# A graph layer's edge sum and a state-space branch put into one block of instructions

## The chip, the core and the metric

One core of a Trainium2 chip runs the whole network in one launch. The metric is the device time of that launch in microseconds (us). The engines are PE (TensorE), DVE (VectorE), ACT (ScalarE) and POOL (GpSimd); SP only issues DMAs. Each engine runs its own queue of instructions in program order and waits at semaphores for the others.

## What is computed

3125 nodes with 256 features, and 53,125 edges sorted by target. Two layers; the second one's graph part has a local and a global side:

```
# layer 2, graph part; x: rows after layer 1, z = norm(x)
proj   = (z @ gat_w.T).reshape(n, 4, 64)
e      = leaky_relu(s_src[src] + s_tgt[tgt], 0.2)          # per edge and head
attn   = exp(e - max) / segment_sum(exp(e - max), tgt)
agg    = segment_sum(proj[src] * attn, tgt)                # edge sum
h_local = norm(elu(agg + z + gat_b))

perm   = argsort(deg + deg_noise); xs = z[perm]            # state-space branch
xc, zz = split(xs @ in_proj_w.T)
xc     = silu(sum_k shift(xc, 3 - k) * conv_w[:, k] + conv_b)   # 4 taps
dbc    = xc @ x_proj_w.T ; dt = softplus(dbc[:, :16] @ dt_proj_w.T + dt_b)
h      = exp(dt * A) * h + dt * xc * B_t                   # scan along the rows, 16 states
y      = ((sum_states h * C_t) + xc * D) * silu(zz) @ out_proj_w.T
h_attn = norm(z + y[inv])
gate   = sigmoid(h_local @ wl.T + h_attn @ wg.T)
h      = gate * h_local + (1 - gate) * h_attn              # then ff, norm, 8 experts
```

The local and the global side both start from z and meet in the gate.

## The kernel before

Rows are padded to 3200, 25 tiles of 128. Edges lie as 128 partitions by 416 columns, in 52 groups of 8 columns. The program is a list of stages; each is a block in which every engine has its own instructions, and each ends with a barrier of all engines. So the order of stages sets the order of work, and within a block the order is each engine's program and its semaphores.

`program` runs: the first graph layer (`first_layer_stage`, then nodes), the slice layer (norm, assign, attention, mix), the second graph layer (`later_layer_stage`), its nodes (`nodes("g1", ...)`, which on SP also stores x and z in DRAM), elu with the spreading of z rows to their rank (`spread_rows_stage`, 25 indirect writes on POOL), then the branch: `sequence_stage` (transposes, in_proj on PE, convolution as 8 operations per chunk of 400 columns on DVE, silu on ACT), `x_proj_stage` (x_proj, dt_proj, softplus with a series for small values, on DVE, ACT and POOL), `scan_stage`, `out_proj_stage`; then the collecting of rows, norms, gate and feed-forward, and the experts.

**The edge sum** (class `Sum`, used by both graph layers). POOL's `fetch` gathers, for each column, 128 rows of 264 numbers from a table in DRAM into a ring of slots (`got`, 6 groups deep in the first layer, 4 in the second; L538). DVE's `find(g, n)` has five small steps per group (L578 to L587) that make scores and running maxima; it is done for group g+2 between the adds of group g, at columns 1 to 5. ACT's `power` exponentiates (L543), and `weigh` scales each gathered row into one of four PSUM banks, four instructions per column (L553). DVE's `add` scales the carry (L599) and adds column after column (L613). SP stores each group (L526). At the end `cross_vector` and `cross_pe` carry sums over partitions into `carried`. Ahead of the sum the stage norms rows, projects them, stores the table, and places target scores by edge (`Scores.place`, 25 indirect writes on POOL, L476).

**The scan** (`scan_stage`). 4 spans of 800 rows, 16 states, 2 halves of the channels: 128 units. Per unit: ACT makes the decay in PSUM (L1688), POOL multiplies the input by a B row into `feed` (L1700), DVE scans (L1719) and multiplies by a C row into `seen` (L1728), PE adds `seen` up in PSUM through an identity (L1762). DVE issues scan(i+1) ahead of see(i). SP broadcasts the B and C rows from DRAM into 4 slots.

Of the kernel before, what the change touches and what calls it, by code (L numbers as in the profile page):

```python
# [14 lines left out]
P = 128  # L15
NODES, DIM = 3125, 256
# [17 lines left out]
TAPS, RANK, STATES = 4, 16, 16  # L34
EXPERTS = 8
# [229 lines left out]
class NormTable:  # L265
# [4 lines left out]
    def __init__(self, st, C, D, X, XN, W, a_src, a_dst, esd, banks, loaded):  # L270
# [3 lines left out]
        self.slots = TILES if XN is not None else 8  # L274
# [136 lines left out]
class Counts:  # L411


    HOTS = 8

    def __init__(self, st, C, name, hist, iota, loaded, hot=None):
        self.C, self.hist, self.iota, self.loaded, self.name, self.st = C, hist, iota, loaded, name, st
        self.lo, self.hi = st.sb(f"{name}_lo", [P, STREAM], I32), st.sb(f"{name}_hi", [P, STREAM], I32)
        self.lo16, self.hi16 = st.sb(f"{name}_lo16", [P, STREAM], BF16), st.sb(f"{name}_hi16", [P, STREAM], BF16)
        self.hot_lo = st.sb(f"{name}_hot_lo", [P, self.HOTS, GROUP, P], BF16) if hot is None else hot.hot_lo  # L420
        self.hot_hi = st.sb(f"{name}_hot_hi", [P, self.HOTS, GROUP, TILES], BF16) if hot is None else hot.hot_hi
        self.prepared, self.hots, self.used = (st.sem(f"{name}_{n}") for n in ("prepared", "hots", "used"))
# [74 lines left out]
class Sum:  # L497


    LANES, RUNS, TOPS = 4, 2, 4  # L500

    def __init__(self, st, C, D, ed, banks, ring):
        self.C, self.D, self.ed, self.RING, self.st = C, D, ed, ring, st
# [5 lines left out]
        self.wide, self.masked, self.masked_t = (st.sb(n, [P, HEADS, P]) for n in ("wide", "masked", "masked_t"))  # L509
# [21 lines left out]

    def fetch(self, pool, g):
        slot = g % self.RING
        if g >= self.RING:
            pool.wait_ge(self.weighs, (g - self.RING + 1) * GROUP)
        for u in range(GROUP):
            col = g * GROUP + u
            pool.indirect_dma_start(self.got[:, slot, u, :], None, self.D["table"],  # L538
                                    bass.IndirectOffsetOnAxis(self.C["src_idx"][:, col:col + 1], 0)).then_inc(self.arrived[slot].sem, 16)
# [5 lines left out]
    def weigh(self, act, g):  # L545
        act.wait_ge(self.exped, g + 1)
        for u in range(GROUP):
            col = g * GROUP + u
            if col >= self.LANES:
                act.wait_ge(self.adds, col - self.LANES + 1)  # L550
            for h in range(HEADS):
                cells = slice(h * (HD + 1), (h + 1) * (HD + 1))
                ins = act.activation(self.lanes[col % self.LANES][:, cells], self.got[:, g % self.RING, u, cells], ACT.Copy, scale=self.weight[:, g % 2, h, u + 1:u + 2])  # L553
            ins.then_inc(self.weighs, 1)
            if u == 3 and g + 1 < GROUPS:
                self.power(act, g + 1)
            if u == 4:
                if g >= self.RUNS:
                    act.wait_ge(self.stored[g % self.RUNS], 16 * (g // self.RUNS))
                act.activation(self.run[:, g % self.RUNS, :, HSUM:HROW], self.top[:, g % self.TOPS, :, 1:].rearrange("p h j -> p j h"), ACT.Copy).then_inc(self.topped, 1)  # L560
# [33 lines left out]

    def add(self, v, g):
        heads = lambda a: a.rearrange("p (h d) -> p h d", h=HEADS)
        v.wait_ge(self.exped, g + 1)
        v.wait_ge(self.adds, g * GROUP)
        v.tensor_tensor(heads(self.scaled[:]), heads(self.run[:, (g - 1) % self.RUNS, GROUP - 1, 0:HSUM]),  # L599
                        self.weight[:, g % 2, :, 0].unsqueeze(2).to_broadcast([P, HEADS, HD + 1]), ALU.mult).then_inc(self.scales, 1)  # L600
        if g >= self.RUNS:
# [1786 lines left out]
```

## Time and profile before

| | us |
|---|---|
| median of 3 runs | 3267.02 (3262.6 to 3271.73) |
| profiled execution | 3268.63 |
| its span | 3266.9 |
| busy: PE / DVE / ACT / POOL | 1414.5 / 1827.7 / 1414.5 / 1247.9 |

The span is taken from the first to the last instruction of the profiled execution. Busy times are summed over the whole span and say nothing of which engine sets the pace in a stage. That is read stage by stage: which engine is full there, and which wait ends last. The chain of waits that the page prints only reaches back over the experts, since a barrier stands before them.

### The profile page before, as it was taken

Reading aid. Unit: us, or ns where it says so; the run is one execution under the profiler, and the core shown is the slowest. Engines: PE = TensorE matmul, PEld = TensorE weight load, DVE = VectorE, ACT = ScalarE, POOL = GpSimd, SP = SyncE. Lnnn points to the kernel's source line nnn. Section 1 sums busy time; section 2 is a strip of 40 time slices with the busy share of each in tenths; the row PEclk is TensorE's granted clock in tenths of the full one; section 3 lists DMA queues with packets and bytes.
Section 4 is the critical chain, followed back from the end, with each engine's and each line's share of the span. In section 5 each row is a group of like instructions: output and inputs, shape, how many; then the busy total and the mean of one; then the engine's idle time right before and its main releaser. Section 6 shows DMA issues by size and latency. Waiting matters only on the chain. (4 is left out here: it accounts for less than half of the span.)

```text
span 3266.9 us, 26133 instructions
## 1 busy us (share of the span) xinstructions
PE 1414.5 (43%) x5643; PEld 871.5 (27%) x5643; DVE 1827.7 (56%) x3690; ACT 1414.5 (43%) x4597; POOL 1247.9 (38%) x1182
## 2 busy tenths in 40 slices
PE   4200000026976000000105315555628829999998
PEld 4100000014745000000103102222314515555556
DVE  8787677867734344444474689999553271111111
ACT  2098888822202577787612313333224412222223
POOL 2767777630003777777432336555220000000000
PEclk8555555557968555555557659999959969999999
DMA  4256766520002566666532014444250110000000
GB/s 130 66 195 231 239 220 215 196 68 8 0 15 66 177 211 215 214 214 213 181 116 94 6 56 141 136 136 134 86 180 0 39 43 4 3 7 7 6 7 7
DMA packets 143516, 349.82 MB, mean 107 GB/s; under 512 B 33782, under 2 KB 82421, under 8 KB 129910
## 3 DMA queue, kind: packets, MB, share of 16 engines
q1 hardware_dynamic: 96982, 222.49, 19.3%
q0 software_dynamic: 46400, 125.94, 13.4%
q14 instruction: 98, 0.80, 0.1%
q8 instruction: 36, 0.59, 0.1%
HBM read 207.21 MB, written 141.13 MB: 107 GB/s over the span
## 5 line engine op out<-in xcount | busy, mean ns | idle before, releaser
L538 POOL DMA_INDIRECT first_got<-table_d,src_idx x416 | 401.4, 965 | 197.5 <-issue 120.3
L553 ACT ACTIVATE later_bank<-later_got,later_weight 128x65 f32<-128x65 f32 x1664 | 405.2, 298 | 109.8 <-DVE later_run L613 109.7
L538 POOL DMA_INDIRECT later_got<-table_d,src_idx x416 | 399.3, 960 | 126.8 <-issue 125.6
L553 ACT ACTIVATE first_bank<-first_got,first_weight 128x65 f32<-128x65 f32 x1664 | 405.6, 299 | 72.7 <-DVE first_run L613 72.5
L2147 ACT ACTIVATE experts_h<-experts_p,experts_shift,experts_scale 128x512 f32<-128x512 f32 (+1 forms) x224 | 151.7, 727 | 355.8 <-PE experts_p L2093 235.3
L2198 DVE SCALAR_TENSOR_TENSOR X<-experts_y_ps,experts_share,X 128x256 f32 (+1 forms) x200 | 83.5, 478 | 391.1 <-PE experts_y_ps L2110 391.1
L2071 POOL COPY experts_xt<-HLT 128x512 f32 (+2 forms) x14 | 7.5, 568 | 735.2 <-DVEq L2204 460.6
L1700 POOL TENSOR_TENSOR scan_feed<-RAW,scan_rows 128x800 f32<-128x800 f32 x128 | 223.0, 1743 | 165.0 <-DVE scan_seen L1728 157.4
L1762 PE MATMUL scan_y_ps<-scan_seen,ident 128*128 128x400 f32 x512 | 206.7, 528 | 161.8 <-DVE scan_seen L1728 161.8
L641 PE MATMUL later_bank<-ident,later_wide 128*128 128x128 f32 x8 | 2.1, 441 | 560.3 <-DVEq L620 560.3
L613 DVE SCALAR_TENSOR_TENSOR first_run<-first_run,same_prev,first_bank 128x260 f32<-128x260 f32 x364 | 173.7, 477 | 41.8 <-ACT first_bank L553 39.5
L2110 PE MATMUL experts_y_ps<-expert_wo,experts_h 128*128 128x256 f32 x800 | 187.4, 387 | 12.9 <-DVEq L2201 12.9
L613 DVE SCALAR_TENSOR_TENSOR later_run<-later_run,same_prev,later_bank 128x260 f32<-128x260 f32 x364 | 173.4, 476 | 32.6 <-ACT later_bank L553 30.4
L1719 DVE TENSOR_TENSOR_SCAN scan_state<-scan_decay,scan_end,scan_feed 128x800 f32<-128x800 f32 x96 | 180.7, 1882 | 19.3 <-ACT scan_decay L1688 18.3
L2093 PE MATMUL experts_p<-experts_xt,expert_w 128*128 128x512 f32 (+1 forms) x448 | 185.3, 557 | 12.5 <-ACT experts_h L2147 12.5
L2102 PE MATMUL experts_p<-experts_h,expert_w 128*128 128x512 f32 (+1 forms) x448 | 181.2, 547 | 0.2 <-ACT experts_h L2147 0.2
L2110 PEld LDWEIGHTS experts_y_ps<-expert_wo,experts_h 128*128 128x128 f32 x800 | 154.4, 194 | 54.9 <-issue 35.6
L1762 PEld LDWEIGHTS scan_y_ps<-scan_seen,ident 128*128 128x128 f32 x512 | 88.3, 191 | 280.1 <-DVE scan_seen L1728 240.5
L578 DVE TENSOR_TENSOR later_score<-later_got,later_ed 128x32 f32<-128x32 f32 x52 | 11.1, 214 | 254.9 <-DMA later_got<-table_d,src_idx 254.9
L641 PE MATMUL first_bank<-ident,first_wide 128*128 128x128 f32 x8 | 2.1, 441 | 347.1 <-DVEq L620 347.1
L641 PEld LDWEIGHTS later_bank<-ident,later_wide 128*128 128x128 f32 x8 | 1.8, 328 | 560.7 <-DVEq L620 560.7
L1688 ACT ACTIVATE scan_decay<-DT,scan_a 128x800 f32<-128x800 f32 x128 | 117.5, 918 | 62.9 <-DVE scan_state L1719 62.9
(427 smaller groups left out, 3312.0 us busy)
## 6 DMA issues: line engine op xcount, KB each, us to landing
sums_d<-first_run SPq DMA_DIRECT2D x52, 1056.0 KB, 4.5
sums_d<-later_run SPq DMA_DIRECT2D x52, 1056.0 KB, 4.8
scan_rows<-bc_d SPq DMA_DIRECT2D x128, 400.0 KB, 4.3
first_got<-table_d,src_idx POOLq DMA_INDIRECT x416, 3.0
later_got<-table_d,src_idx POOLq DMA_INDIRECT x416, 2.9
expert_w<-in_L_ffn_W SPq DMA_DIRECT2D x2, 2048.0 KB
table_d<-first_out_rows SPq DMA_DIRECT2D x25, 132.0 KB, 1.7
table_d<-later_out_rows SPq DMA_DIRECT2D x25, 132.0 KB, 1.8
```

What stands on the lines that cost most here:

```text
L538: pool.indirect_dma_start(self.got[:, slot, u, :], None, self.D["table"], bass.IndirectOffsetOnAxis(self.C["src_idx"][:, col:col + 1], 0)) ...
L553: ins = act.activation(self.lanes[col % self.LANES][:, cells], self.got[:, g % self.RING, u, cells], ACT.Copy, scale=self.weight[:, g % 2, ...
L613: v.scalar_tensor_tensor(self.run[:, g % self.RUNS, u, 0:HSUM], self.run[:, g % self.RUNS, u - 1, 0:HSUM] if u else self.scaled[:], self.C ...
L1688: act.activation(decay[m][:, 0:SPAN], DT[:, m, cols(span)], ACT.Exp, scale=a[:, m, s:s + 1]).then_inc(decays, 1)
L1700: pool.tensor_tensor(feed[:, m, :], U[:, m, cols(span)], rows[:, n % SLOTS, 0, :], ALU.mult).then_inc(feeds, 1)
L1719: v.tensor_tensor_scan(state[:, m, :], decay[m][:, 0:SPAN], feed[:, m, :], start, ALU.mult, ALU.add).then_inc(scans, 1)
L1762: ins = pe.matmul(y_ps[m][c][:, 0:CHUNK], C["ident"][:], seen[:, m, c * CHUNK:(c + 1) * CHUNK], start=False, stop=s == STATES - 1)
L2093: ins = pe.matmul(p1[m][:, 0:n], w1[:, e, k, m * P:(m + 1) * P], xt[:, slot, k, 0:n], start=(k == 0), stop=(k == KT - 1))
L2102: ins = pe.matmul(p2[m][:, 0:n], w2[:, e, k, m * P:(m + 1) * P], h1[:, e % 2, k, 0:n], start=(k == 0), stop=(k == KT - 1))
L2110: ins = pe.matmul(y_ps[t // 2][:, t % 2, :], h2[:, e % 2, k, t * P:(t + 1) * P], wo[:, e, k, :], start=(k == 0), stop=(k == KT - 1))
L2147: ins = act.activation(h[:, e % 2, m, 0:n], ps[m][:, 0:n], ACT.Relu, bias=shift[:, layer, col], scale=scale[:, layer, col])
L2198: ins = v.scalar_tensor_tensor(row, y_ps[t // 2][:, t % 2, :], share[:, slot, t, e:e + 1], row, ALU.mult, ALU.add)
```

## The change

`later_layer_stage` is split in two. `later_begin_stage` does the norm, the table, the placing and spreading of target scores. It also stores x and z, and spreads the z rows to their rank on POOL, ahead of `place`. `later_streams_stage` holds the edge sum and the whole branch. `spread_rows_stage`, `sequence_stage`, `x_proj_stage`, `scan_stage` and `out_proj_stage` are gone; the class `Mamba` has their work as a generator per engine. Each `yield` ends a step, and `Side.after(col)` runs as many steps as `pace` allows after column `col` of the edge sum: 64 steps (8 per span) over columns 0 to 143, then 224 units over columns 144 to 415.

- Spans have 512 rows: 6 full ones and one of 128. A unit is one state and one half of the channels of a span; `feed`, `state` and `seen` have 4 slots each.
- The convolution is folded into the weights: `fold` is in_proj times a tap, and PE makes 4 taps x 2 products per half, 16 of 512 columns per span, from transposed rows kept with a history of 3.
- XC, GATE, DT and U of a span go to DRAM and come back for the scan (4 x 512 KB per span).
- POOL runs its steps 19 columns behind its gathers, ACT two columns ahead of its own column.
- In the edge sum, `shares[g]` columns of a group are weighed by ACT; the rest are multiplied by DVE in one instruction (`own`). The share is 4 of 8 in groups 0 to 17 and in the last group, else 8. There are three PSUM banks instead of four in the second layer. The last group's `find` comes after the adds of the group before.
- First layer: 7 ring slots instead of 6, 6 groups fetched ahead of `place` as before; one-hot slots 5 instead of 8, four normed rows in flight instead of eight; the last group is shared 4 and 4.
- `nodes` for the second layer no longer stores x and z; it loads z back (`reload`), and the last sum waits for it. `elu_stage` stands alone.

```diff
 class Sum:
+    def fetch_one(self, pool, col):
+        g, u = divmod(col, GROUP)
+        slot = g % self.RING
+        if g >= self.RING and u == 0:
+            pool.wait_ge(self.weighs, self.act_before[g - self.RING + 1])
+            if self.owns_before[g - self.RING + 1]:
+                pool.wait_ge(self.selves, self.owns_before[g - self.RING + 1])
...
+    def add_one(self, v, col):
+            if share < GROUP:
+                v.tensor_tensor(self.own[:, 0:GROUP - share, :].rearrange("p u (h d) -> p u h d", h=HEADS),
...
+        if 1 <= u < 6 and g + 2 < GROUPS - 1:
+            self.step.wait()
+            self.find(v, g + 2, u - 1)
...
+class Side:
+    def after(self, col):
+        while self.n < self.pace(col - self.lag):
+            self.n += 1
+            next(self.steps, None)
...
+class Mamba:
+    def gpsimd(self, pool):
...
+            if m == 0:
+                pool.wait_ge(self.b_in[n % self.SLOTS], 16 * (n // self.SLOTS + 1))
+            if i >= self.DEEP:
+                pool.wait_ge(self.scans, i - self.DEEP + 1)
+            pool.tensor_tensor(self.feed[:, i % self.DEEP, 0:W], self.U[:, self.slot(c), m, 0:W], self.rows[:, n % self.SLOTS, 0, 0:W], ALU.mult).then_inc(self.feeds, 1)
+            yield
...
+            v.tensor_tensor_scan(self.state[:, i % self.DEEP, 0:W], self.decay[m][:, 0:W], self.feed[:, i % self.DEEP, 0:W], start, ALU.mult, ALU.add).then_inc(self.scans, 1)
...
+            v.tensor_tensor(self.seen[:, i % self.DEEP, 0:W], self.state[:, i % self.DEEP, 0:W], self.rows[:, n % self.SLOTS, 1, 0:W], ALU.mult).then_inc(self.seens, 1)
...
+def later_streams_stage(nc, st, C, D, G, ed):
+    RING, FIRST = 4, 18
+    shares = [GROUP // 2 if g < FIRST or g == GROUPS - 1 else GROUP for g in range(GROUPS)]
+    def pace(col):
+        if col < 0:
+            return 0
+        if col < FIRST * GROUP:
+            return col * Mamba.STEPS // (FIRST * GROUP)
+        return Mamba.STEPS + (col - FIRST * GROUP) * len(mamba.units) // (STREAM - FIRST * GROUP)
...
+            side = Side(mamba.sync(sp), pace)
+            next(side.steps)
+            for col in range(STREAM):
+                side.after(col)
+                if col % GROUP == GROUP - 1:
+                    summed.store(sp, col // GROUP)
...
+            side = Side(mamba.gpsimd(pool), pace, 19)
+            for col in range(STREAM):
+                summed.fetch_one(pool, col)
+                side.after(col)
...
+            side = Side(mamba.vector(v), pace)
+            for col in range(STREAM):
+                summed.add_one(v, col)
+                side.after(col)
...
+        stage("later", later_streams_stage, C, D, A, C["ed"])
...
+            nodes("g1", HL, XN, A["L1_gnn_gat_b"], True, "z")
+            stage("elu", elu_stage, C, D, HL)
```

## Rows read from the trace of the kernel before

**Rows 1.** Table of stretches: edge sum, nodes, elu, sequence, x_proj, scan, out_proj.
```profile
core 0: us, PE busy (x) PEld busy (x) DVE busy (x) ACT busy (x) POOL busy (x), PEclk, DMA share, GB/s
1058.00:1622.70 564.70, 5.16 (x20) 4.28 (x20) 250.83 (x793) 418.77 (x1769) 400.30 (x417) 0.50 0.60 201
1622.70:1700.40 77.70, 16.12 (x50) 9.37 (x50) 59.16 (x77) 11.15 (x31) 27.03 (x28) 0.61 0.38 130
1700.40:1742.40 42.00, 0.00 (x0) 0.00 (x0) 15.84 (x15) 6.36 (x5) 29.31 (x25) 0.50 0.45 156
1742.40:1812.40 70.00, 51.28 (x178) 31.61 (x178) 40.89 (x82) 23.72 (x46) 0.00 (x0) 0.87 0.17 55
1812.40:1938.40 126.00, 25.71 (x64) 9.22 (x64) 98.76 (x52) 33.05 (x28) 43.26 (x12) 0.59 0.02 4
1938.40:2336.50 398.10, 221.26 (x544) 95.45 (x544) 360.91 (x274) 129.72 (x227) 223.03 (x128) 0.98 0.42 132
2336.50:2367.20 30.70, 24.30 (x100) 20.66 (x100) 0.00 (x0) 9.56 (x25) 0.00 (x0) 0.87 0.35 116
```
**Rows 2.** Waits from 1100 to 1594: us in total, times, longest.
```profile
DVE later_score L578 <- DMA later_got<-table_d,src_idx: 233.1, 49, 5.2
```
**Rows 3.** Timeline, two groups of the edge sum: start us, us, engine, [idle before].
```profile
1195.55 0.21 DVE L578 TENSOR_TENSOR later_score<-later_got,later_ed 128x32 f32<-128x32 f32 x1 [4.97 <-DMA later_got<-table_d,src_idx]
...
1205.88 0.23 DVE L578 TENSOR_TENSOR later_score<-later_got,later_ed 128x32 f32<-128x32 f32 x1 [4.99 <-DMA later_got<-table_d,src_idx]
```
**Rows 4.** Groups by form, whole span: count, busy us, mean ns, idle before.
```profile
L553 ACT ACTIVATE later_bank<-later_got,later_weight 128x65 f32<-128x65 f32 x1664 | 405.2, 298 | 109.8 <-DVE later_run L613 109.7
L538 POOL DMA_INDIRECT later_got<-table_d,src_idx x416 | 399.3, 960 | 126.8 <-issue 125.6 <-ACT later_bank L553 1.2
L1700 POOL TENSOR_TENSOR scan_feed<-RAW,scan_rows 128x800 f32<-128x800 f32 x128 | 223.0, 1743 | 165.0 <-DVE scan_seen L1728 157.4 <-DMA scan_rows<-bc_d 7.1 <-DVE scan_state L1719 0.5
L1719 DVE TENSOR_TENSOR_SCAN scan_state<-scan_decay,scan_end,scan_feed 128x800 f32<-128x800 f32 x96 | 180.7, 1882 | 19.3 <-ACT scan_decay L1688 18.3 <-DVE scan_seen L1728 1.0
L613 DVE SCALAR_TENSOR_TENSOR later_run<-later_run,same_prev,later_bank 128x260 f32<-128x260 f32 x364 | 173.4, 476 | 32.6 <-ACT later_bank L553 30.4
L1728 DVE TENSOR_TENSOR scan_seen<-scan_state,scan_rows 128x800 f32<-128x800 f32 x128 | 124.2, 971 | 0.2 <-PE scan_y_ps L1762 0.2
L1688 ACT ACTIVATE scan_decay<-DT,scan_a 128x800 f32<-128x800 f32 x128 | 117.5, 918 | 62.9 <-DVE scan_state L1719 62.9
```
**Rows 5.** Timeline of x_proj: DVE and POOL with both inputs in SBUF.
```profile
1890.63 3.55 POOL L1563 TENSOR_TENSOR RAW<-DT,XC 128x1600 f32<-128x1600 f32 x1 [11.11 <-DVEq L1626]
1890.65 5.21 DVE L1608 SCALAR_TENSOR_TENSOR x_proj_near<-DT 128x1600 f32<-128x1600 f32 x1 [0.16 <-DVE DT L1625]
...
1897.52 1.52 POOL L1568 TENSOR_SCALAR x_proj_short<-x_proj_e 128x1600 f32<-128x1600 f32 x1 [3.34 <-ACT x_proj_e L1585]
...
1905.85 1.82 DVE L1621 SCALAR_TENSOR_TENSOR x_proj_short<-x_proj_short,x_proj_e 128x1600 f32<-128x1600 f32 x1
```
**Rows 6.** Timeline of POOL in the nodes stage: first and last of ten gathers.
```profile
1642.32 1.36 POOL L962 DMA_INDIRECT g_nodes_got<-sums_d,last_edge  x1 [0.30 <-issue]
...
1655.53 1.12 POOL L962 DMA_INDIRECT g_nodes_got<-sums_d,last_edge  x1 [0.30 <-issue]
```
**Rows 7.** Timeline of POOL in the first layer.
```profile
176.80 0.96 POOL L538 DMA_INDIRECT first_got<-table_d,src_idx  x1 [18.22 <-ACT first_bank L553]
```
**Rows 8.** Timeline of the second layer: normed rows, first gather, first carry, last elu.
```profile
1017.43 1.71 DVE L339 TENSOR_SCALAR XN<-X,later_n_mv,later_n_rstd 128x256 f32<-128x256 f32 x5
...
1060.03 0.98 POOL L538 DMA_INDIRECT later_got<-table_d,src_idx  x1 [0.30 <-issue]
...
1084.29 0.42 DVE L599 TENSOR_TENSOR later_scaled<-later_run,later_weight 128x260 f32<-128x260 f32 x1
...
1719.15 1.49 DVE L1828 TENSOR_TENSOR HL<-HL,elu_low 128x1280 f32<-128x1280 f32 x1 [0.49 <-ACT elu_low L1835]
```
**Rows 9.** A table load of ACT (timeline), PE's products after a pause (chain).
```profile
1899.11 1.28 ACT L1589 ACT_TABLE_LOAD   x1
...
2681.27 5.97 PE experts_p L2093 x8
...
2688.95 3.67 PE experts_p L2093 x8
```

More of the change, by code:

```diff
@@ L731, in _ @@
             pool.wait_ge(src_load, 16)
-            for g in range(AHEAD):
+            for g in range(AHEAD - 1):
                 summed.fetch(pool, g)
@@ L735, in _ @@
             scores.fetch_first(pool)
-            for g in range(AHEAD, GROUPS):
+            for g in range(AHEAD - 1, GROUPS):
                 summed.fetch(pool, g)
@@ L888, in _ @@
             table.load_weights(sp)
+            sp.dma_start(D["x"].rearrange("(t p) d -> p t d", p=P), X[:]).then_inc(kept, 16)
             scores.store_clear(sp)
             table.store_table(sp)
+            sp.dma_start(D["z"].rearrange("(t p) d -> p t d", p=P), XN[:]).then_inc(kept, 16)
             scores.load(sp)
-            for g in range(GROUPS):
-                summed.store(sp, g)
-            summed.all_stored(sp)
+            table.table_stored(sp)
+            sp.wait_ge(kept, 32)
             sp.wait_ge(table.ed_stored, 16)
@@ L918, in _ @@
             summed.begin(v)
-            scores.spread(v)
             summed.find_first(v)
-            for g in range(GROUPS):
-                summed.add(v, g)
+            for col in range(STREAM):
+                summed.add_one(v, col)
+                side.after(col)
+            side.rest()
             summed.cross_vector(v)
@@ L926, in _, with nodes_stage @@
         def _(pe):
-            table.table_pe(pe)
+            for _ in mamba.pe(pe):
+                pass
             summed.cross_pe(pe)
-def nodes_stage(nc, st, C, D, out, base, bias, global_top):
+def nodes_stage(nc, st, C, D, out, base, bias, global_top, based=None):
     numbers = st.sb("numbers", [P, P], I32)
@@ L2300, in program @@
                 slice_layer(XN, XT, X)
[L2301 to L2313 removed]
+            stage("begin", later_begin_stage, C, D, A, X, XN, C["ed"])
+        stage("later", later_streams_stage, C, D, A, C["ed"])
+        graphs.close()
+        with ExitStack() as ctx:
+            HL, XN = rows_of(ctx, "HL"), rows_of(ctx, "XNR")
+            nodes("g1", HL, XN, A["L1_gnn_gat_b"], True, "z")
+            stage("elu", elu_stage, C, D, HL)
         with ExitStack() as ctx:
```

959 lines of the change are left out of this document (509 added, 450 removed).

## Prediction

> **What bounds the kernel now.** I read in this order: the kernel's table of stretches, then the waits inside the second graph layer, then the groups of instructions, then single stretches of the timeline. The table [rows 1] shows seven stretches in a row, from the second layer's edge sum to the output projection of the state-space branch. They add up to 1309.2 us, and in each another engine has slack: in the edge sum (564.7) PE is empty and DVE busy for 250.8; in the scan (398.1) DVE is busy for 360.9, POOL for 223.0, ACT for 129.7. Nothing in the reference makes the branch wait for the edge sum: both start from the same normalised rows. So the work can be laid over one another, up to the sum on the busiest engine.
>
> In the edge sum the limit is POOL's issue of gathers. A group of 8 columns repeats every 10.33 us [rows 3], POOL spends 0.96 + 0.30 = 1.26 us on each of 8 gathers [rows 4], that is 10.1, and DVE's idle time ends with the landing of a gather (233.1 us in 49 waits) [rows 2]. Per group DVE works 250.8/52 = 4.8 us and ACT 418.8/52 = 8.1 [rows 1]. In the scan the limit is DVE: 1.88 + 0.97 us for 800 columns of one unit [rows 4].
>
> The experts' stage, the slices and the first layer's arithmetic are the same code in both kernels, so they keep their times; what counts is the stretch from 1060.0, the first gather of the second layer [rows 8], to the end of the output projection at 2367.2 [rows 1]: 1307.2 us.
>
> **Part by part: what each engine gets in the new block.** The gathers don't change in number: 416, 8 per group.
>
> Columns 0 to 143 (18 groups) run beside projections, convolution and softplus. POOL: 144 gathers at 1.26 = 181, and two operations of 1024 columns on each of 6 full spans. Those cost 1.5 and 3.55 us for 1600 columns [rows 5], so 1.0 + 2.3, in all 20. Gathers are dearer beside DVE operations that read SBUF twice: under back-to-back operations of 1.5 us ten gathers stand 13.2/9 = 1.47 apart instead of 1.26 [rows 6]. DVE will be in such operations for somewhat over half the time, so I add 0.12 each, 17. POOL: 218. DVE: a group costs 4.8 + 1.2 for its own multiply of 4 columns (1040 elements at the 1.14 ns of the 1.82-us row [rows 5]) = 6.0, times 18 = 108; a span has ten operations of 1024 elements at 1.2 and two from PSUM at 0.7, 13.4, times 6 and a narrow one: 86. With waits for POOL's two operations per span (below), 18: 212. ACT: half the weighing, 18 x 4.3 = 78; seven operations per span, 7.3 x 6 = 44; and three to four table loads of 1.28 per span [rows 9], 36: 158. PE: 20 products of 512 columns per span; 8 cost 5.97 us in the first pass after a pause and 3.67 in the next [rows 9], so some 12 us per span, beside the 26 to 30 us that a span has; it delays ACT's silu by a few us. Bound: POOL, 218. ACT waits for PE, POOL for ACT's exponential and DVE for POOL, all in program order, and I put 3 us per span on it: **240 us** (218 to 290). The convolution leaves DVE (8 operations of 0.4 to 0.6 us per chunk, inside the 40.9 us of its stretch [rows 1]).
>
> Columns 144 to 415 (34 groups) run beside 224 units of the scan, 6.6 per group; 192 units have 512 columns, the last 32 only 128. DVE: scan and see at 512 columns, by the slope between 128x800 and the 1600-column rows [rows 4, 5], 1.25 + 0.66 less 0.1 overlap = 1.81; times 6.6 is 12.0; with 4.8 for the group, 16.8. Now the port. When a DVE operation with both inputs in SBUF meets a POOL multiply, one waits for all of the other: the DVE operation begun 0.02 us after POOL's 3.55 us took 5.21 against 1.82 alone [rows 5]. The scan itself reads its decay from PSUM and runs beside POOL's feed at the usual 1.88 [rows 4]. So `see`, `scaled` and the five small steps can be held, 12.6 operations per group. POOL is in a feed for 6.6 x 1.11 = 7.3 of about 20 us (1.743 us for 800 columns [rows 4]); 36% of 12.6 starts, half a feed each, is 2.5. DVE: **19.4 us per group**. POOL: 8 gathers at 1.33 = 10.6, feeds 7.4, their waits 0.8: 18.8. ACT: 8.1 + 6.6 x 0.62 (0.918 for 800 [rows 4]) + 0.7 = 12.9, hidden. PE has one product per unit, hidden.
>
> DVE and POOL are both nearly full, in program order, and coupled twice: DVE's find of group g+2 (at column 1 of group g) needs all 8 gathers of that group, and POOL's unit, placed 19 columns behind its gathers, needs a scan four units back. Counted in columns, POOL may be held until DVE is at about column 8g-3, and has then a feed, a gather and 2.9 us of landing to do before DVE comes to column 8g+1, some 8 us later. That leaves 2 to 3 us of slack, which uneven columns will eat now and then. I add 1.6 us: **21 us per group**. The nearest rows can't price this, as nothing before has two such streams: below, the 19.4 itself; above, no overlap of the held pieces, 30 (a rival). The last 4.9 groups, with narrow units, are POOL's: 14. Span changes with 2 MB of reloads, 12 in all. 29.1 x 21 + 4.9 x 14 + 12 = **692 us** (620 to 830).
>
> Around it: the rows are now spread inside the begin stage, 25 POOL writes of 1.26 = 32 us between clear and `place`. DVE makes the rows from 1017.4 on [rows 8], so the writes end at 1050 and `place`, which used to run behind the table, comes after. It costs 25 x 1.26 again, then as before the load and the four scans, a barrier of 3, and only then the first gather: 1097 instead of 1060.0, **+37**. SP has the stores of x and z in the same stage, under POOL's time. From first gather to first add stays 24.3 [rows 8]. The crossing and the barrier take 14, plus 1 for `finish`: 15. Nodes: 77.7 [rows 1], the reload of z hidden, since it is needed some 60 us in. Elu without the spread: the last add starts at 1719.2 [rows 8], then one store and a barrier: 27 instead of 42.0.
>
> First layer: its last work is POOL-bound too, and POOL had stood 18.2 us for a free ring slot at 176.8 [rows 7]. A seventh slot takes 8 gathers into that hole, 10.1 us. The shorter ring of one-hots costs DVE about 4 us ahead of it, of which 1.5 reaches POOL. At the end the split last group gives about 2. Sum -10 (-14 to +3).
>
> **The sum.** 1060.0 + 37 + 24.3 + 240 + 692 + 15 + 77.7 + 27 = 2173.0, against 2367.2: -194. With -10 for the first layer: -204. The profiled execution took 3268.6 us (span 3266.9), against a median of 3267.0: 3268.6 - 204 = **3064 us**.
>
> One rule differs from a row. The Trainium skill (SBUF — State Buffer, "Who interferes with whom") says that a `tensor_tensor` takes only the read side of the pair shared by DVE and GpSimd, and infers that it doesn't hold up GpSimd's descriptors. Here gathers go from 1.26 to 1.47 beside such operations [rows 6], so the row speaks against it, and I go by the row.
>
> **Rivals.** (1) Tight: the streams fit with no loss. 19.4 per group and 218 in the first part: -47 - 22 = 2995 us. For it: the slack above; against it: two nearly full engines without deep buffers. (2) Loose: each group loses 4 us more (25), the first part takes 280: +116 + 40 + 10 = 3230. For it: the gather's landing will rise with reloads in the queues; SP also stores the sums in order and can hold a B row back behind a group's end. (3) Slower: the find's wait and the feed's wait close into one loop. POOL stays held until DVE's scan, and then DVE stands at column 1 for POOL's four last columns (4 x 2.3) and a landing. A group is then 19.4 + 9.2 + about 1.5 = 30, and a narrow one 18: 29.1 x 9 + 4.9 x 4 = +282, **3346 us**. It decides from 21 + 204/29.1 = 28 us per group on. Against it: the count of columns above leaves POOL ahead. (4) Gathers cost 1.26 throughout, as that page has it: only the first part and the narrow end gain, 17 + 3: 3044. (5) The change doesn't do what it says: DVE and POOL exclude one another so fully that streams run in turn, and the long stretch is as long as before: 3268.
>
> **How the numbers follow.** Forecast 0.52 (3010 to 3130), tight 0.13, loose 0.20, slower 0.10, (4) 0.03, (5) 0.02. A range of 2990 to 3240 leaves out half of tight, (3) and (5), about 0.2. A measurement of this kernel can tell about 0.3%, 10 us. Faster: 0.52 + 0.13 + 0.20 + 0.03 = 0.88; same 0.02; slower 0.10.
>
> **What would show it.** The block from its first gather to `carried` takes about 970 us, 240 + 24 of them before the first `state`. In the second part `find` recurs every 21 us, DVE is busy for over 85% and POOL (with its issue time) for about 85%. `seen` is lengthened in a third of cases. The first POOL wait in the first layer shrinks from 18 to 8 us. It is wrong if `score` waits for gathers for more than 4 us per group, if ACT is found stalled at its silu for over 10 us per span, or if the nodes' stage waits for the reload.

## The result, and the profile after

The changed kernel takes 3205.76 us (median of 4 runs, 3203.13 to 3209.49) against 3266.53 before: a ratio of 0.9814, interval 0.9802 to 0.9827. That is 61 us less, or 1.9%, where 204 were forecast. The time lies inside the range of 2990 to 3240, but outside the forecast's 3010 to 3130; of the rivals, the loose one (3230) is nearest. The profiled execution has a span of 3204.6 us, 62.3 less than before. The output projection's end, 2367.2 before, has become the end of elu at 2304.8: 62.4 earlier, so all of the difference lies ahead of that point.

Table of stretches of the changed kernel: first gather to first add, first part, second part to 2183 in two rows, crossing, nodes, elu (they answer to [rows 1]).

```profile
core 0: us, PE busy (x) PEld busy (x) DVE busy (x) ACT busy (x) POOL busy (x), PEclk, DMA share, GB/s
1100.40:1124.50 24.10, 3.82 (x11) 2.42 (x12) 6.87 (x20) 5.28 (x18) 18.54 (x19) 0.50 0.69 219
1124.50:1426.00 301.50, 157.87 (x381) 69.59 (x379) 206.47 (x381) 153.29 (x424) 202.01 (x171) 0.74 0.61 205
1426.00:2134.00 708.00, 393.87 (x496) 123.68 (x497) 588.48 (x850) 383.56 (x1327) 514.40 (x429) 0.61 0.57 175
2134.00:2183.00 49.00, 26.04 (x70) 17.54 (x69) 35.67 (x102) 35.51 (x144) 22.07 (x37) 0.53 0.52 163
2183.00:2203.00 20.00, 8.25 (x29) 6.55 (x28) 5.25 (x13) 1.01 (x2) 0.00 (x1) 0.50 0.15 61
2203.00:2280.90 77.90, 15.88 (x50) 9.37 (x50) 59.26 (x77) 11.17 (x31) 27.04 (x28) 0.61 0.28 87
2280.90:2304.80 23.90, 0.00 (x0) 0.00 (x0) 15.73 (x15) 6.35 (x5) 0.00 (x0) 0.50 0.40 137
```

Beside the sum of the prediction, in its order: first gather 1087 forecast and 1100.5 measured (+13.5); to the first add 24.3 and 24.1; first part 240 and 301.5 (+61.5); second part 692 and 757.1 (+65.1); crossing 15 and 19.9 (+4.9); nodes 77.7 and 77.9; elu 27 and 23.9 (-3.1). Together +142, which is the miss. The +65.1 is +76 of 512-column units (699 us, or 29.1 groups of 24.1, against 611 and 12 for span changes) and -11 of the narrow end (58 against 69). Below, "first part" is from the first `scaled` to the first scan, "second part" from there to the end of the last scan.

Waits of the second part (1426 to 2183): us in total, times, longest.

```profile
POOL later_arena L1298 <- DMA later_rows<-bc_d: 123.8, 26, 11.1
DVE later_score L601 <- DMA later_got<-table_d,src_idx: 115.1, 20, 10.2
POOL later_arena L1298 <- DVE later_arena L1365: 46.3, 37, 6.6
```

POOL, at its feed (L1298), waits 124 us for a row of B; DVE waits 115 for gathers. One such place in the timeline (start us, us, engine, idle before):

```profile
1527.84 0.32 SPq L1045 DMA_DIRECT2D later_rows<-bc_d  x1
1537.87 0.32 SPq L538 DMA_DIRECT2D sums_d<-later_run  x1
1538.23 0.43 SPq L1042 DMA_DIRECT2D later_rows<-bc_d  x1
1539.05 1.77 POOL L551 DMA_INDIRECT later_got<-table_d,src_idx  x1 [0.16 <-issue]
1540.45 0.21 DVE L601 TENSOR_TENSOR later_score<-later_got,ed 128x32 f32<-128x32 f32 x1
...
1544.49 1.27 POOL L1298 TENSOR_TENSOR later_arena<-later_U,later_rows 128x512 f32<-128x512 f32 x1 [3.67 <-DMA later_rows<-bc_d]
...
1569.46 0.24 DVE L601 TENSOR_TENSOR later_score<-later_got,ed 128x32 f32<-128x32 f32 x1 [8.45 <-DMA later_got<-table_d,src_idx]
```

SP issues nothing from 1527.84 on, because its next instruction is the store of the group's sums, which waits for the group's last add. Only at 1538.23 does it ask for the next row of B. It lands 6.3 us later, POOL stands for it at 1544.49, and the gathers queued behind that feed are late: `score` then stands for 8.45 us. The first `score` of the pair had no wait. (This place has a change of span as well: four reloads are asked for from 1543.49 on.) The mean distance of two `score` over 27 groups is 24.1 us.

The forms of the second part (count, busy us, mean ns), which answer to [rows 4]:

```profile
L1298 POOL TENSOR_TENSOR later_arena<-later_U,later_rows 128x512 f32<-128x512 f32 x192 | 256.4, 1335 | 157.8 <-DMA later_rows<-bc_d 110.8 <-DVE later_arena L1365 32.3 <-DVE later_U L1341 12.1
L1365 DVE TENSOR_TENSOR_SCAN later_arena<-later_bank,later_end,later_arena 128x512 f32<-128x512 f32 x160 | 203.7, 1273 | 4.6 <-issue 4.6
L1375 DVE TENSOR_TENSOR later_arena<-later_arena,later_rows 128x512 f32<-128x512 f32 x192 | 179.2, 933 | 0.0
```

The scan costs 1.27 (forecast 1.25) and is never held. `see` (L1375), 0.66 alone, has a mean of 0.933: some 70 of its 192 wide instances are longer than 0.75.

The first part, PE, ACT and DVE in one span of rows:

```profile
1160.25 15.48 PE L1145 MATMUL later_bank<-later_arena,later_fold 128*128 128x512 f32 x32 [9.59 <-DVE later_DT L1349]
1175.57 3.60 PE L1151 MATMUL later_bank<-later_arena,later_w_in 128*128 128x512 f32 x8
...
1175.77 0.69 ACT L1231 ACTIVATE later_XC<-later_bank,later_conv_b 128x512 f32<-128x512 f32 x1 [5.88 <-PE later_bank L1145]
...
1180.83 0.48 DVE L649 SCALAR_TENSOR_TENSOR later_run<-later_run,same_prev,later_bank 128x260 f32<-128x260 f32 x1 [8.66 <-ACT later_bank L572]
```

The 16 products of the convolution stand as 32 records and take 15.5 us. ACT waits for them at silu, the weighing is behind that in ACT's order, and DVE's add stands 8.66 us. In its last group the first part has one more stand of DVE:

```profile
1385.61 0.57 SPq L1050 DMA_DIRECT2D later_DT<-dt_d  x1
...
1393.66 1.45 SPq L538 DMA_DIRECT2D sums_d<-later_run  x2
...
1407.23 0.48 DVE L649 SCALAR_TENSOR_TENSOR later_run<-later_scaled,same_prev,later_bank 128x260 f32<-128x260 f32 x1 [15.37 <-DMA sums_d<-later_run]
```

SP asks for the first span's four reloads and eight rows of B and C from 1385.61 on, and for the store of a group's sums only behind them, at 1393.66. The store lands 13.5 us later (the median of the 52 is 5.0), and DVE, which may not write that buffer before, is idle for 15.37 us. And the start of the program: POOL's first iota, at 1.17 us before, with 0.66 of idle time ahead of it:

```profile
8.61 0.23 POOL L759 IOTA first_iota<- 128x128 int32 x1 [8.10 <-issue]
...
71.38 1.53 POOL L551 DMA_INDIRECT first_got<-table_d,src_idx  x1 [57.78 <-DMA table_d<-first_out_rows]
...
191.29 0.94 POOL L551 DMA_INDIRECT first_got<-table_d,src_idx  x1 [7.56 <-ACT first_bank L572]
```

### The profile page after: what moved, and what is told of

Same layout as the page of the kernel before. It is cut to its first block and busy times, and to the rows that moved or that the text cites. A ratio compares the mean times of both kernels' runs of the same rounds, so it can differ in the third digit from the quotient of the medians.

```text
span 3204.6 us, 26496 instructions
## 1 busy us (share of the span) xinstructions
PE 1677.7 (52%) x5719; PEld 932.9 (29%) x5719; DVE 1927.3 (60%) x3855; ACT 1373.5 (43%) x4398; POOL 1338.2 (42%) x1280
## 5 line engine op out<-in xcount | busy, mean ns | idle before, releaser
L1188 PE MATMUL later_bank<-later_arena,ident 128*128 128x512 f32 (+1 forms) x448 | 368.4, 924 | 336.3 <-DVE later_arena L1375 334.7
L551 POOL DMA_INDIRECT later_got<-table_d,src_idx x416 | 461.6, 1110 | 116.0 <-issue 85.9
L572 ACT ACTIVATE later_bank<-later_got,later_weight 128x65 f32<-128x65 f32 x1360 | 341.9, 300 | 44.0 <-DVE later_run L649 44.0
L1298 POOL TENSOR_TENSOR later_arena<-later_U,later_rows 128x512 f32<-128x512 f32 (+1 forms) x224 | 271.9, 1216 | 185.2 <-DMA later_rows<-bc_d 123.8
L1259 ACT ACTIVATE later_bank<-later_DT,later_a 128x512 f32<-128x512 f32 (+1 forms) x224 | 143.8, 642 | 346.1 <-DVE later_arena L1365 343.4
L1188 PEld LDWEIGHTS later_bank<-later_arena,ident 128*128 128x128 f32 x448 | 105.9, 287 | 579.5 <-DVE later_arena L1375 569.0
L1365 DVE TENSOR_TENSOR_SCAN later_arena<-later_bank,later_end,later_arena 128x512 f32<-128x512 f32 (+1 forms) x192 | 218.9, 1140 | 7.1 <-issue 4.6
L1375 DVE TENSOR_TENSOR later_arena<-later_arena,later_rows 128x512 f32<-128x512 f32 (+1 forms) x224 | 188.9, 844 | 0.0
L453 PE MATMUL first_bank<-first_dst_hot_hi,first_dst_hot_lo 128*128 128x25 bf16 x832 | 40.1, 184 | 231.7 <-DVE first_dst_hot_hi L446 231.7
L649 DVE SCALAR_TENSOR_TENSOR later_run<-later_run,same_prev,later_bank 128x260 f32<-128x260 f32 x288 | 135.6, 471 | 24.8 <-ACT later_bank L572 24.3
L1145 PE MATMUL later_bank<-later_arena,later_fold 128*128 128x512 f32 (+1 forms) x224 | 102.1, 623 | 84.9 <-DVE later_DT L1349 68.7
```

What stands on the lines that cost most here:

```text
L572: ins = act.activation(self.lanes[n % self.LANES][:, cells], self.got[:, g % self.RING, u, cells], ACT.Copy, scale=self.weight[:, g % 2, h ...
L649: v.scalar_tensor_tensor(self.run[:, g % self.RUNS, u, 0:HSUM], self.run[:, g % self.RUNS, u - 1, 0:HSUM] if u else self.scaled[:], self.C ...
L1188: pe.matmul(self.y_ps[m][:, 0:W], C["ident"][:], self.seen[:, i % self.DEEP, 0:W], start=False, stop=s == STATES - 1).then_inc(self.sums, 1)
L1259: act.activation(self.decay[m][:, 0:W], self.DT[:, self.slot(c), m, 0:W], ACT.Exp, scale=self.a[:, m, s:s + 1]).then_inc(self.decays, 1)
L1298: pool.tensor_tensor(self.feed[:, i % self.DEEP, 0:W], self.U[:, self.slot(c), m, 0:W], self.rows[:, n % self.SLOTS, 0, 0:W], ALU.mult).th ...
L1365: v.tensor_tensor_scan(self.state[:, i % self.DEEP, 0:W], self.decay[m][:, 0:W], self.feed[:, i % self.DEEP, 0:W], start, ALU.mult, ALU.ad ...
```

## The experiments

Times are medians; ratios are to the kernel before on the same chip (3268 to 3269 us in these calls).

**The loop of the second part.** Three theories: ROWS (a B row asked for behind the store holds POOL), CLOSE (the feed is placed too few columns behind the gathers), PORT (DVE's work with its mutual exclusions is the limit already).

```diff
-            side = Side(mamba.sync(sp), pace)
+            side = Side(mamba.sync(sp), pace, -4)
```

> Edit: in the block of the second layer, SP runs its part of the branch 4 columns ahead of its stores of the sums (lag -4 instead of 0), so a B row is asked for before the store that waits for the end of the group. In the changed kernel POOL waits 123.8 us in 26 waits for B rows (L1298) and DVE 148.6 us for gathers at score (L601). Theory ROWS (a B row asked for behind the in-order store holds POOL, and with it the gathers): B waits below 30 us, score waits below 60 us, the second part (first scan to last scan, 757 us in the changed kernel) 50 to 80 us shorter, time about 3145. Theory CLOSE (the feed stands only 19 columns behind the gathers, so the gathers come too late for find whatever releases the feed): B waits turn into waits for the scan, time within 15 us of 3206. Theory PORT (DVE's own work with the operations that exclude one another sets 23 us per group): the waits go, seen and the small steps get longer instead, within 15 us of 3206.

```diff
-            side = Side(mamba.gpsimd(pool), pace, 19)
+            side = Side(mamba.gpsimd(pool), pace, 23)
```

> Edit: POOL's units stand 23 columns behind its gathers instead of 19. Theory CLOSE: score waits fall from 148.6 to below 50 us and the second part (757 us) is 50 to 80 us shorter, time about 3145. Theory ROWS alone: POOL still waits for B rows about 120 us, but the gathers that stood behind these waits are now issued ahead of them, so score waits fall as well; DVE meets late feeds instead at L1365, more than 20 us in all; gain 30 to 60, time about 3160. Theory PORT: within 15 us of 3206.

> Both edits, B rows asked for 4 columns ahead and POOL's units 23 columns behind. If ROWS and CLOSE name two separate losses, this gains more than either alone (second part about 640 us, time near 3090, where DVE is busy for over 95% of it). If they are two cures of one loss, it is within 15 us of the better of the two. PORT: within 15 us of 3206.

The same line with 18:

> Edit of the changed kernel: POOL's units stand 18 columns behind its gathers instead of 19. With lag 23 the second part took 685.0 us, with 19 757.1. Theory CLOSE as the prediction's third rival has it (find of group g+2 at column 8g+1 needs gather 8g+23, POOL's feed is at most four units, 4.9 columns, ahead of the scans, so 18 + 4.9 leaves POOL at column 8g+23.9 and the two waits close a loop): a group takes about 30 us, second part 850 to 950 us, time 3300 to 3400. Rival LINEAR (each column of lag is worth (757 - 685)/4 = 18 us): second part about 775 us, time about 3224. ROWS alone: no change, 3206.

Measured: rows ahead 3152.2 (ratio 0.9647, 0.9631 to 0.9663), second part 694.2 us but first part 312.2 against 301.5; lag 23 3131.2 (0.9582, 0.9566 to 0.9598), 685.0; both 3134.9 (0.9595, 0.9579 to 0.9611), 683.9; lag 18 3306.2 (1.0113, 1.0096 to 1.0130), 853.6, a `score` every 27.7 us. The waits of the second part, with rows ahead:

```profile
POOL later_arena L1298 <- DMA later_rows<-bc_d: 45.0, 8, 11.6
DVE later_score L601 <- DMA later_got<-table_d,src_idx: 40.9, 13, 7.4
```

with lag 23, where DVE has none at `score`:

```profile
POOL later_arena L1298 <- DMA later_rows<-bc_d: 66.6, 20, 9.1
```

and with lag 18:

```profile
DVE later_score L601 <- DMA later_got<-table_d,src_idx: 208.2, 30, 12.5
POOL later_arena L1298 <- DMA later_rows<-bc_d: 203.0, 31, 12.8
```

So ROWS and CLOSE are one loop with two places to open it: either edit wins 63 or 72 us in the second part, both together no more than the better one. The edit of SP moves all its steps of the branch, not only the rows: in the first part its wait for ACT's silu then stands ahead of a store of sums, DVE is idle for 10.0 us until 1227.59 for that store, and the first part grew by 10.7. With 18 columns POOL can be at most 18 + 4.9 columns ahead of DVE, where find needs gathers 22 ahead and landed; each late row is then paid in full, and the kernel is slower than before. One column of lag moved the time by 100 us (18 to 19), the next four by 75. PORT alone is out as the cause of the 65 us.

**What bounds it once the loop is open.** With both edits DVE is idle for only 11.8 us of 683.9 (gaps over 0.15 us), but `see` has a mean of 1.217 us.

```diff
-            pool.tensor_tensor(self.feed[:, i % self.DEEP, 0:W], self.U[:, self.slot(c), m, 0:W], self.rows[:, n % self.SLOTS, 0, 0:W], ALU.mult).then_inc(self.feeds, 1)
+            pool.tensor_tensor(self.feed[:, i % self.DEEP, 0:8], self.U[:, self.slot(c), m, 0:8], self.rows[:, n % self.SLOTS, 0, 0:8], ALU.mult).then_inc(self.feeds, 1)
```

> Base: B rows asked for 4 columns ahead and POOL's units 23 columns behind (3134.9 us; second part 683.9 us, DVE idle for only 11.8 of it, seen 1.217 us on the mean over its 192 wide units). Edit: POOL's feed multiplies 8 elements per partition instead of 512, with the same order and the same semaphores, so most of the feed isn't computed. Theory PORT (a DVE operation with both inputs in SBUF is held for POOL's multiply, and this is now the bound): seen falls to about 0.67 us, the five small steps and scaled to their values of the first kernel, together some 125 us, and the second part is 550 to 590 us, time about 3020. Rival WORK (DVE's own work fills 684 us, and seen is longer for the reads of two streams of DMA): seen stays above 1.0 us, second part above 650 us.

Measured: 2980.9 (0.9125, 0.9109 to 0.9140), second part 534.4 us, and `see` at its price alone:

```profile
L1375 DVE TENSOR_TENSOR later_arena<-later_arena,later_rows 128x512 f32<-128x512 f32 x192 | 127.6, 665 | 0.0
```

149.5 us went with POOL's multiply, and it is DVE's operations that got shorter: its busy time fell from 667.8 to 512.4. `see` makes 106 of it (192 times 0.552); the small steps of find and `scaled` are held as well and fell from 95 to 47. A `score` comes every 16.8 us, the 4.8 + 12.0 of the prediction without the port, where it came every 21.8. WORK falls.

The same with nothing left out: the scan writes its state over the decay in PSUM, so that `see` has one input in SBUF. Base is the kernel of the last paragraph of this section (3101.6 us).

```diff
-            v.tensor_tensor_scan(self.state[:, i % self.DEEP, 0:W], self.decay[m][:, 0:W], self.feed[:, i % self.DEEP, 0:W], start, ALU.mult, ALU.add).then_inc(self.scans, 1)
+            v.tensor_tensor_scan(self.decay[m][:, 0:W], self.decay[m][:, 0:W], self.feed[:, i % self.DEEP, 0:W], start, ALU.mult, ALU.add).then_inc(self.scans, 1)
...
-            v.tensor_tensor(self.seen[:, i % self.DEEP, 0:W], self.state[:, i % self.DEEP, 0:W], self.rows[:, n % self.SLOTS, 1, 0:W], ALU.mult).then_inc(self.seens, 1)
+            v.tensor_tensor(self.seen[:, i % self.DEEP, 0:W], self.decay[m][:, 0:W], self.rows[:, n % self.SLOTS, 1, 0:W], ALU.mult).then_inc(self.seens, 1)
...
+                act.wait_ge(self.seens, i - KT + 1)
```

> Edit of the same kernel (about 3104 us): the scan writes its state over the decay it reads, in PSUM, instead of into SBUF, so that see has only one input in SBUF; DVE does scan and see of a unit in turn instead of one scan ahead, and ACT waits for see before it fills the bank again (one end copy per unit instead of one per two). Theory PORT: see is not held by POOL's multiply any more, its mean falls from 1.13 us to 0.67 to 0.75, 70 to 85 us over 192 units; new waits of DVE for the scan ahead of see and for the decay take 20 to 50 of it: time 3050 to 3090. If the two inputs don't matter and POOL's multiply holds every DVE operation that reads SBUF, see stays above 1.0 us and the time is above 3110.

`see` fell to 0.692, but the time rose to 3305.1 (1.0108, 1.0091 to 1.0125): a miss on the time. Its waits from 1450 to 2250:

```profile
ACT later_end L1262 <- DVE later_arena L1376: 381.0, 178, 5.8
POOL later_got L551 <- ACT later_bank L572: 257.5, 28, 10.9
DVE later_run L649 <- ACT later_bank L572: 214.0, 138, 2.3
```

ACT's units stand 2 columns ahead of its weighing, and it now waits there for a `see` that DVE reaches 2.4 columns later. So ACT was set level with its weighing in the second part, and, beside it, 1 column ahead (`side.lag = -1`):

```diff
+                if col == FIRST * GROUP:
+                    side.lag = 0
```

> Edit of the kernel with the state in PSUM (3305.1 us): in the second part ACT's units stand level with its weighing instead of 2 columns ahead of it. There see fell to 0.692 us, but DVE waited 214 us for ACT's weighing, since ACT stands in program order at its end copy for see of two units back (2.4 columns) ahead of two columns of weighing. Theory PORT with ORDER: with ACT level, see stays at 0.69 us, DVE's waits for the weighing fall below 60 us and the time is 3020 to 3090, below the 3101.6 of the same kernel with its state in SBUF. Rival: the bank itself (decay is written only after see has read) costs DVE 1 to 1.5 us per unit whatever ACT's place is: time above 3200.

> The same with ACT's units 1 column ahead of its weighing. Theory ORDER: between the two others, 3100 to 3220, as one of the two columns is still held. The rival that blames the bank: the same as with ACT level, above 3200.

Level: 3040.4 (0.9302, 0.9286 to 0.9319), second part 623.6 us, in `score` steps of 19.8. One ahead: 3045.9 (0.9313, 0.9298 to 0.9329), where 3100 to 3220 was expected: one column of lead costs nothing that the intervals can tell and two cost 265, so it is a threshold, where I had expected a slope. The rival that blamed the bank falls. Of the 59.6 us by which the second part is shorter than the base's 683.2, 49.6 are busy time of DVE (651.6 to 602.0). The rest is idle time, and may come from ACT's new place, which wasn't tried alone. The find steps and `scaled` aren't cured: they take 112 us here, 99 in the base and 47 without the multiply. `see` and the gathers in the base and here (ns min/median/max; base first):

```profile
L1375 DVE TENSOR_TENSOR later_arena<-later_arena,later_rows x224: 255/693/2389, 1396.0 to 2077.1; 128x512 f32<-128x512 f32 x96, 128x128 f32<-128x128 f32 x16
L551 POOL DMA_INDIRECT later_got<-table_d,src_idx x180: 942/1258/1467, 1452.2 to 1939.0; - x180
```

```profile
L1376 DVE TENSOR_TENSOR later_arena<-later_bank,later_rows x224: 283/692/693, 1394.1 to 2016.4; 128x512 f32<-128x512 f32 x96, 128x128 f32<-128x128 f32 x16
L551 POOL DMA_INDIRECT later_got<-table_d,src_idx x199: 942/989/1002, 1450.9 to 1939.3; - x199
```

No `see` is longer than 0.693 any more, and no gather longer than 1.002, though POOL's multiply is whole. The edit also took the scan's writes out of SBUF, but these don't lengthen gathers: of the base's 180, the 104 that begin inside a `see` have a median of 1.262 us, and the 39 that begin inside a scan 0.947, at most 0.992. The Trainium skill (SBUF — State Buffer, "Who interferes with whom") says that a DVE instruction with at most one input in SBUF, outside the modes that use both ports, doesn't contend with GpSimd; these rows agree.

**The first part.** The yields move in ACT, and likewise in SP ahead of its stores of XC and GATE:

```diff
             yield
+            yield
             if c < SPANS:
                 if c >= 2:
                     act.wait_ge(self.xc_kept[slot], 16 * (c // 2))
...
             yield
-            yield
             if c < SPANS:
                 act.wait_ge(self.bm, c + 1)
```

> Edit: in the first part, ACT's silu of a span and its copy of dbc stand one step (2.25 columns) later in the turn, and SP's stores of their results as well. In the changed kernel DVE waits 46.0 us for ACT's weighing in the first part, ACT 45 us at its silu for the convolution on PE. Theory CONV (the first part, 301.5 us where 240 were forecast, is long because a span's convolution on PE, about 12 us at the granted clock, ends after ACT comes to its silu, and ACT then holds the weighing): ACT's silu waits below 15 us, first part 20 to 40 us shorter. Rival GATHERS (first part is POOL's own 245 us of work and issue plus its waits for ACT's exponential): within 8 us of 301.5. The second part doesn't change.

```diff
-                for tap in range(TAPS):
+                for tap in range(TAPS - 1, TAPS):
```

> Edit of the changed kernel (3205.8 us): the convolution takes only its last tap, 4 products per span instead of 16; the other three taps are left out. In the changed kernel 32 records of it take 15.48 us, 24 products of a span some 23 us, where the prediction put 12 us per span. Theory CONV (the first part is long for PE's products, through ACT's wait at silu and the weighing behind it): 12 products less are 11.6 us per span less, ACT's silu waits fall from 45 us to below 10, and the first part falls from 301.5 us to 265 to 280. Rival GATHERS: within 8 us of 301.5.

Silu one step later: 3192.1 (0.9763, 0.9746 to 0.9779), first part 285.2, DVE's waits for the weighing 46.0 to 18.9 us. A gain of 16 where 20 to 40 were expected. One tap: 3181.5 (0.9729, 0.9713 to 0.9745), first part 270.2, that wait 3.2 us; ACT waits 2.4 us at silu instead of 51.5. So PE's convolution cost the first part 31 us, half of the miss. GATHERS falls for that half. The second part grew by 4.9 and 6.7 us, so the times fell by 13.6 and 24.2 only.

```diff
-    RING, FIRST = 4, 18
+    RING, FIRST = 4, 14
```

> Edit of the kernel with lag 23, silu later and 8 slots (about 3104 us): the first part has 14 groups of columns instead of 18, so the scan starts 32 columns earlier, and ACT and DVE share the weighing in 14 groups only. In that kernel the first part takes 277 us (15.4 per group) and the second 684 (20.1 per group). Theory GATHERS (the first part is set by POOL's issue, 8 gathers at 1.38 a group): 4 groups less are 44 us less, the second part gets 4 groups at 6 us of DVE, 24 more; time about 3084. Theory CHAIN (in the first part a span's chain, DVE's bias, convolution on PE, silu on ACT, dbc, bias, sets 42 us per span whatever the gathers do): the first part stays at 265 to 277, time 3110 to 3130.

3106.0 (0.9501, 0.9485 to 0.9517), against 3101.6 for its base: within each other's spread. The first part fell from 276.1 to 252.9, by 5.8 us a group, the second rose by 30. Neither theory: gathers would have made it 11, a chain 0. The stand of DVE for the store behind the reloads is in this version too (14.1 us), and in every other one (14.1 to 16.6): it is about half of the 30 us of the miss that are left with one tap. No run takes it away, so its worth in time isn't shown. What the rest, some 15 us, stands on isn't settled.

**The first layer and the begin stage.**

```diff
-        self.slots = TILES if XN is not None else 4
+        self.slots = TILES if XN is not None else 8
```

> Edit of the changed kernel: the ring of normalised rows in the first layer has 8 slots again instead of 4; nothing else. In the changed kernel the first gather of the first layer is at 71.4 us against 58.3 before; DVE waits 15.6 us for PE at its rows there, against 5.3 before. Theory SLOTS (the ring of four holds DVE's rows, so the table is late): the first gather comes 5 to 6 us earlier, and the time is 4 to 6 us shorter, about 3200; the other 7.5 us, by which POOL's first iota is late, stays. Rival HOLE (the 7.6 us that POOL still stands for a free slot at 191.3 us takes it all up): the wait grows by as much and the time is within 2 us of 3206.

> Edit of the changed kernel (3205.8 us): the first layer is as in the kernel before (8 slots, 8 one-hots, a ring of 6, last group weighed by ACT alone). The prediction gave the first layer's edits 10 us of gain; in the changed kernel its nodes stage starts at 684.2 us against 678.5 before, and POOL's first iota is 7.5 us late. Theory SLOTS: the four slots lost 8 to 10 us and the seventh ring slot won them back; the nodes stage then starts at 684 to 687 us, and the time is within 5 us of 3206. The late iota: if it comes from the first layer's edits it goes, and the nodes stage starts at 678; if it comes from the rest of the program it stays.

Slots: the first gather comes at 61.7 instead of 71.4, the first layer's nodes stage starts at 674.1 instead of 684.2, but the time is 3203.7 (0.9802, 0.9786 to 0.9819), whose interval holds the changed kernel's ratio. The block's first gather came 11 us earlier and its end 4. POOL's wait for a free slot stayed at 7.6 us, so the gain isn't lost there, as HOLE had it. But 61.7 is the best case: the first gather is at 65.7 to 66.5 in the seven other versions with 8 slots, against 68.1 to 72.9 in all with 4. Whether the edit is worth anything in time stays open. First layer as before: 3214.0 (0.9830, 0.9814 to 0.9847), nodes at 689.4, outside both expectations; so the edits together won 5 us of trace. In time the ratios differ by 0.0016, 5 us, and their intervals overlap. POOL's first iota stays late:

```profile
8.31 0.23 POOL L759 IOTA first_iota<- 128x128 int32 x1 [7.80 <-issue]
```

It was at 8.3 to 9.1 us in every changed version. It comes with the rest of the program; by what way, no run shows.

The writes of the rows set behind `place`, with lag 23, silu later and 8 slots:

> Four edits of the changed kernel together: POOL's units 23 columns behind (75 us in its own run), silu one step later (14 us in its own run), 8 slots in the first layer (0 to 6), and in the begin stage the writes of the branch's rows placed behind place instead of ahead of it. Of the last: in the changed kernel POOL writes the rows from 1024.2 to 1055.6, place runs to 1087.7, then come the load and four scans up to 1097.4, and the first gather is at 1100.5. With place first, the load and the scans run beside the writes: first gather 7 to 10 us earlier. Sum of all: 95 to 105 us less, 3100 to 3110. If silu's gain is taken up by the waits that lag 23 leaves in the first part (297 us), 3110 to 3120.

> The changed kernel with three edits: POOL's units 23 columns behind, silu one step later, 8 slots in the first layer; the writes of the rows ahead of place, as in the changed kernel. With the writes behind place as well it took 3109.6 us, and its begin stage (from the memset of the table's rows to the first gather) 95.9 us against 89.1 in the changed kernel. Theory PLACE (the writes fill the time in which POOL otherwise stands for the table): the begin stage is 89 us again, time 3100 to 3106. Rival: what stands between them is the spread of single executions (the block's first parts differ by 3 to 5 us from run to run), and the time is 3107 to 3113.

3109.6 (0.9521, 0.9505 to 0.9537) and, with the writes ahead as in the change, 3101.6 (0.9490, 0.9474 to 0.9505). The begin stage took 95.9 us with `place` first and 89.4 with the writes first: the writes fill the time in which POOL would stand for the table's rows. Placing the writes behind `place` was expected to bring the first gather 7 to 10 us earlier and made the stage 7 us longer; PLACE holds in the trace, while the two times' intervals just touch. The three edits sum to 104 us against the changed kernel.

## Why the prediction was wrong, step by step

**The structure held.** Five of the seven stretches became one block, the gathers and the scan overlap, and no stage behind it changed. First gather to first add, nodes and elu came within 3.1 us; the begin stage took 89.1 us from its memset of the table's rows to the first gather against 54.8 before, +34.3 for +37. The scan, the count of lengthened `see` (some 70 of 192 for "a third") and the DVE work without the port (16.8 a group) were right.

**The second part, +65.1.** The failing step is "I add 1.6 us: 21 us per group": it took the loop between find and feed as open with 2 to 3 us of slack. The count of columns had the loop, and its third rival named it; what it left out is that a feed also waits for its B row, and that SP asks for that row only when the store of the group is through. That eats the slack every other group: 24.1 us a group. It is the second rival nearly to the number (25 us, with SP's in-order store as its mechanism), which had 0.20. Of the signs given, DVE was busy for 83% (over 85% forecast), and `score` waited 3.4 us a group on the mean (the bound was 4, but it came as nothing and 8 in turn). ACT's 51.5 us at silu are 7 to 9 per span, where the bound was 10, and the nodes didn't wait for the reload. So no sign of being wrong showed, with a miss of 142 us: they were set too wide.

**A size that was off inside it.** The port was put at 2.5 us a group. With the loop open, taking POOL's multiply away brought a group from 21.8 to 16.8 us: 5.0. The 21.8 is near the forecast's 21 only because 5.0 stand where 2.5 of port and 1.6 of coupling did.

**The first part, +61.5.** The failing step is "8 cost 5.97 us in the first pass after a pause and 3.67 in the next, so some 12 us per span". Those eight records [rows 9] are four products: each f32 product stands twice in the trace. And a span has 24 products, with two each for dbc and dt, not 20. Measured: 15.48 + 3.60 + 1.92 + 1.98 = 23.0 us per span. With PE that long, "it delays ACT's silu by a few us" became 51.5 us of waits at silu, which sit in ACT's order ahead of the weighing that DVE adds up; the 3 us per span for coupling were the wrong term. Half of the miss is shown so (one tap: 31 us). Of the other half, DVE's stand of 15.4 us for a store queued behind the first span's reloads is seen in the trace but wasn't removed; the prediction had no term for it, since it put the span changes, 12 us, into the second part alone. The rest is open.

**The first layer, +16 (the begin stage gave 3 back).** "Sum -10" was +6.1 at the start of the second layer. The POOL wait shrank from 18.2 to 7.6 as forecast, and the edits won 5 us of trace. But the four slots, which the prediction didn't price, take 5 to 10 us from the first gather, and POOL starts 7.4 us late for a reason outside the first layer.

**Gathers beside operations with two inputs in SBUF.** "I go by the row" was right. Beside the two-input `see`, gathers have a median of 1.258 us in the base, and 0.989 once `see` has one input in SBUF. The Trainium skill (SBUF — State Buffer, "Who interferes with whom") infers that `tensor_tensor` doesn't hold GpSimd's descriptors; these rows speak against it as far as a whole gather goes. A gather also reads its indices from SBUF, and no run tells which of its steps is held. The fourth rival, built on it, was wrong.

## What to carry to other kernels

Where two streams share engines in a fixed order, write for every queue how far each may run ahead, DMA-issuing queues too: an in-order store that waits for a group's end holds back every load behind it, and one column of slack was worth 100 us here, four more 75. A store queued behind reloads is the same trap from the other side. Count a product by what the code issues, not by the trace's records, before taking a unit price. And where DVE and POOL are both full, look first at which DVE operations read SBUF twice: moving one operand to PSUM gave 61 us (some 50 of them in DVE's busy time), after the order of a third engine had been set to match.

## What the runs showed of the hardware

A POOL gather that starts inside a scan takes 0.95 us, and 1.26 when it starts inside a DVE multiply that reads SBUF twice; inside the same multiply with one input in PSUM it takes 0.99. A `see` of 0.66 us takes up to 2.39 beside POOL's multiplies, and with one input in PSUM 0.69 always. A scan that writes its PSUM input's place costs 1.28 us for 512 columns, against 1.27 with the output in SBUF. With it all in place, the fastest version of this study takes 3040.4 us.
